# Attention sums relaid by transfers, reciprocals spread by products, new tail order, scores in front of the maxima's products

**Profile.** The page is one execution under the profiler, slowest core; times in us unless marked ns, Lnnn a source line. Parts: engine busy times, 40 slices in busy tenths (PEclk is TensorE's granted clock), DMA queues, the critical chain, the costliest instruction groups (busy, mean ns, idle before and its releaser), DMA issues.

```text
span 264.1 us, 5805 instructions
## 1 busy us (share of the span) xinstructions
PE 245.4 (93%) x2288; PEld 180.7 (68%) x2288; DVE 186.6 (71%) x433; ACT 158.2 (60%) x266; POOL 82.1 (31%) x94
## 2 busy tenths in 40 slices
PE   6899979998999989999999998997989999999992
PEld 6885457666777867877787786774755877666661
DVE  2746897588878988988897799789486584345303
ACT  2553356675678557566856756666666384774650
POOL 7592494933106225110620005001013733013000
PEclk9999979999999999999999999999999999999998
DMA  6867693303302120330212033000000000002204
GB/s 209 190 251 245 213 249 124 123 10 122 122 2 106 54 92 11 119 124 0 105 56 95 13 117 122 2 2 5 2 2 0 2 1 2 1 2 79 79 2 159
DMA packets 16766, 21.25 MB, mean 80 GB/s; under 512 B 3283, under 2 KB 10387, under 8 KB 16739
## 3 DMA queue, kind: packets, MB, share of 16 engines
q1 hardware_dynamic: 16307, 20.88, 24.2%
q10 hardware_dynamic: 432, 0.00, 0.1%
HBM read 5.77 MB, written 2.10 MB: 30 GB/s over the span
## 4 chain that ended last, share of the span: by engine, by line
PE 68%; DVE 15%; ACT 8%; issue 5%; POOL 2%; DVEq 0%; ACTq 0%; POOLq 0%
PE bank L814 20%; PE bank L876 8%; PE mx L851 7%; PE bank L992 5%; PE sc L863 4%; DVE smax L408 4%; PE bank L935 3%; PE bank L820 3%; ACT probs L633 3%; PE bank L899 3%; PE mx L981 2%; PE bank L906 2%; PE sc L981 2%; DVE x1n L380 2%; DVE stats L369 2%
## 5 line engine op out<-in xcount | busy, mean ns | idle before, releaser
L633 ACT ACTIVATE probs<-sc 128x1024 f32<-128x1024 f32 x64 | 65.4, 1023 | 40.6 <-PE sc L863 39.4
L408 DVE TENSOR_REDUCE smax<-mx 128x4 f32<-128x1024 f32 x60 | 73.1, 1218 | 12.3 <-PE mx L851 11.8
L275 POOL TENSOR_TENSOR var_eps<-mv,eps 128x2 f32<-128x2 f32 (+1 forms) x20 | 4.0, 198 | 143.8 <-DVE mv L374 143.7
L876 PE MATMUL bank<-probs,v 128*32 128x256 f32 x512 | 34.3, 385 | 0.1
L851 PE MATMUL mx<-ks,qs 64*128 64x256 f32 x240 | 30.2, 330 | 3.5 <-DVE smax L408 3.2
L851 PEld LDWEIGHTS mx<-ks,qs 64*128 64x128 f32 x240 | 17.9, 184 | 17.9 <-issue 8.5
L863 PE MATMUL sc<-qs,ks 64*128 64x256 f32 x256 | 26.7, 286 | 0.4 <-ACT probs L633 0.2
L863 PEld LDWEIGHTS sc<-qs,ks 64*128 64x128 f32 x256 | 19.7, 186 | 2.3 <-ACT probs L633 1.3
L876 PEld LDWEIGHTS bank<-probs,v 128*32 128x32 f32 x512 | 13.4, 109 | 10.5 <-issue 1.2
L992 PE MATMUL bank<-probs,u_sb 128*64 128x256 f32 x128 | 17.3, 391 | 0.2 <-ACT probs L690 0.2
L277 POOL TENSOR_TENSOR rstd<-var_eps,minus_half 128x2 f32<-128x2 f32 (+1 forms) x20 | 15.4, 770 | 1.6
(11 more groups left out here) (168 smaller groups left out, 611.2 us busy)
## 6 DMA issues: line engine op xcount, KB each, us to landing
qs<-q_h SPq DMA_DIRECT2D x16, 256.0 KB
ks<-k_h SPq DMA_DIRECT2D x16, 256.0 KB, 2.5
qs<-q_l SPq DMA_DIRECT2D x8, 256.0 KB
ks<-k_l SPq DMA_DIRECT2D x8, 256.0 KB, 2.4
out_y<-xres SPq DMA_DIRECT2D x8, 256.0 KB, 2.3
xres<-in_x SPq DMA_DIRECT2D x1, 1280.0 KB, 6.8
cbuf<-in_ctx SPq DMA_DIRECT2D x1, 960.0 KB, 9.3
xres<-in_x SPq DMA_DIRECT2D x3, 256.0 KB, 3.2
```

Of the source, the lines that this page charges most:

```text
L408: dve.tensor_reduce(smax[:, c, :, :, i].rearrange("p t j -> p j t"), scored[:, :].rearrange("p (j t n) -> p j t n", j=2, t=NT), AX.X, ALU. ...
L633: act.activation(probs[g % 2][:, p % 2 * 2:p % 2 * 2 + 2], sc[:, :].rearrange("p (j t n) -> p j t n", j=2, t=NT), ACT.Exp, scale=SCALE).th ...
L876: last = pe.matmul(chunks(4)[j * W:(j + 1) * W, g % 2], vsb[b % 3][:, t, HG * g + j], probs[g % 2][:, j, t], start=t == 0, stop=t == NT - ...
```

**Old kernel.**

| what | us |
|---|---|
| median of 3 runs (lowest to highest) | 266.79 (265.99 to 266.92) |
| the profiled execution, its time | 265.94 |
| the profiled execution, its span | 264.1 |
| TensorE (PE) busy | 245.4 (93%) |
| VectorE (DVE) busy | 186.6 (71%) |
| ScalarE (ACT) busy | 158.2 (60%) |
| one maximum over 1024 columns on VectorE, L408 | 1.218, 64 times |
| the product by the reciprocals, L425, 256 columns | 0.425, 16 times |
| the low part of the turned sums, L390, 512 columns | 0.692, 8 times |
| two reciprocals of 16 columns from PSUM, L423, idle before them | 4.1 in all |

**Task.**

```python
def attn(x, Wq, bq, Wk, bk, Wv, bv, Wo, bo):            # 16 heads of 16, scores / 4
    scores = jnp.einsum('bhqd,bhkd->bhqk', q, k) / np.sqrt(Dh)
    ctx = jnp.einsum('bhqk,bhkd->bhqd', jax.nn.softmax(scores, axis=-1), v)
    return ctx.transpose(0, 2, 1, 3).reshape(B, S, H * Dh) @ Wo.T + bo
def xattn(passage, ctx, mask):                           # keys and values from ctx (8, 120, 256)
    Up, Uq = relu(passage @ U_w.T), D_param[0] * relu(ctx @ U_w.T)
    return softmax(where(mask, -inf, Up @ Uq^T), axis=2) @ ctx
def ffn(x):
    return (gelu((x @ U1) @ V1 + b1) @ U2) @ V2 + b2
x = x + attn(layernorm(x), ...)
x = x + xattn(layernorm(x), ctx_1024, mask_BxS2_bk1)
x = x + ffn(layernorm(x))
```

**Change tried.** The values lie in the even columns of each head's 32, with the denominator's one in column 1, so that a transfer can pick every second row of the sums: two transfers for each half of a sequence's heads put the sums into 128 channel rows (`att_sum`) and the 16 denominators into 16 rows (`den`). VectorE inverts these 16 rows of 256 columns, splits the result into two parts, and TensorE multiplies the parts with a fixed matrix of ones (`spread`), which repeats each reciprocal over its head's 16 rows. VectorE multiplies sums and reciprocals, and the output projection runs on the product as a plain float product with unsplit weights (their rows reordered on the host). In every place of a turn the scores of `late` now stand in front of the maxima's products of `mid`, the turn of the second normalised rows and all of `prev`'s work move about a turn later, and the tail has a new order: it begins with the turning of the second normalised rows of sequence 5.

```diff
+            def place_attention(b, half):
+                wait(sp, att_ok, b)
+                sp.wait_ge(av_out, 2 * b + half + 1)
+                groups = slice(2 * half, 2 * half + 2)
+                sp.dma_start(att_sum[:, half], att_raw[0:P:2, groups]).then_inc(att_in[half], 16)
+                sp.dma_start(den[half * HC:(half + 1) * HC], att_raw[1:P:W, groups]).then_inc(den_in[half], 16)
...
+                if post is not None:
+                    place_attention(post, 1)
...
-                    for level in range(2):
-                        stack(project, "q", level)
+                    for n in "qk":
+                        for level in range(2):
+                            stack(project, n, level)
+                    if late is not None:
+                        place_attention(late, 0)
                     place_max(mid, 0)
-                    for level in range(2):
-                        stack(project, "k", level)
-                elif mid is not None:
-                    place_max(mid, 0)
+                else:
+                    if late is not None:
+                        place_attention(late, 0)
+                    if mid is not None:
+                        place_max(mid, 0)
...
+                pool.memset(vsb[i][:, :, :, 1:2], 1.0).then_inc(v_init, 1)
...
-            def attention_normed(p, banks):
-                for t in range(NT):
-                    rows = bank[banks[t]].rearrange("p (h w) -> p h w", w=W)
-                    dve.wait_ge(att_ps, NT * p + t + 1)
-                    dve.reciprocal(att_rec[:, t], rows[:, :, DH]).then_inc(att_rc, 1)
-                    dve.wait_ge(att_rc, NT * p + t + 1)
-                    dve.tensor_tensor(att[:, t].rearrange("p (h w) -> p h w", w=DH), rows[:, :, 0:DH],
-                                      att_rec[:, t, :, None].to_broadcast([P, H, DH]), ALU.mult).then_inc(att_ok, 1)
+            def reciprocals(p):
+                for half in range(NC):
+                    dve.wait_ge(den_in[half], 16 * (p + 1))
+                dve.reciprocal(rec[:], den[:]).then_inc(rec_ok, 1)
+                dve.wait_ge(rec_ok, p + 1)
+                if p == 0:
+                    dve.wait_ge(spread_zero, 2)
+                wait(dve, bc_ps, p)
+                dve.tensor_copy(rec_parts[0:H], rec[:]).then_inc(rec_h, 1)
+                dve.wait_ge(rec_h, p + 1)
+                dve.tensor_tensor(rec_parts[W:W + H], rec[:], rec_parts[0:H].bitcast(F32), ALU.subtract).then_inc(rec_l, 1)
+
+            def attention_normed(p, t):
+                for half in range(NC):
+                    dve.wait_ge(att_in[half], 16 * (p + 1))
+                wait(dve, proj_ps, p)
+                dve.wait_ge(bc_ps, p + 1)
+                dve.tensor_tensor(att[:], att_sum[:], chunks(t), ALU.mult).then_inc(att_ok, 1)
...
-                    if p == 1 and prev is not None:
-                        post_mask(prev, 6)
                     if mid is not None:
                         maximum(mid, p)
-                    if p == 0 and project is not None:
-                        low_part(5, xT, xT_h, xT_l, project)
...
-                    if p == (4 if s == 1 else 0) and s + 1 < B:
-                        project_stats(s + 1)
-                    if p == 1 and post is not None:
-                        attention_normed(post, (6, 7))
+                    if s == 1 and p == 3:
+                        project_stats(2)
+                    if p == 0:
+                        if project is not None:
+                            low_part(5, xT, xT_h, xT_l, project)
+                        if prev is not None:
+                            norm_apply(1, prev + 1, x1[prev % 2], x1n, NT)
                     if p == 2:
+                        if prev is not None:
+                            low_part(6, x1T, x1T_h, x1T_l, prev)
                         if project is not None:
                             for c in range(NC):
                                 biased_low(project, "q", c, 5, qp, bq)
-                        if prev is not None:
-                            post_sum(prev)
+                    if p == 3:
                         if post is not None:
-                            low_part(7, attT, attT_h, attT_l, post)
-                    if p == 3:
+                            reciprocals(post)
                         if mid is not None:
                             split_max(mid, 0)
-                        if prev is not None:
-                            post_add(prev, 6)
-                    if p == 4 and post is not None:
-                        first_sum(post, 7)
+                    if p == 4:
+                        if post is not None:
+                            attention_normed(post, 6)
+                        if 1 < s < B - 1:
+                            project_stats(s + 1)
...
                     if p == 5:
                         if project is not None:
                             for c in range(NC):
                                 biased_low(project, "k", c, 5, kp, bk)
-                        if post is not None:
-                            norm_apply(1, post + 1, x1[post % 2], x1n, NT)
+                        if prev is not None:
+                            post_mask(prev, 7)
                     if p == 6:
                         if post is not None:
-                            low_part(7, x1T, x1T_h, x1T_l, post)
...
-                    if p == 7 and mid is not None:
-                        split_max(mid, 1)
-
-            post_mask(LAST - 2, 5)
-            attention_normed(LAST - 1, (6, 7))
+                            first_sum(post, 6)
+                        if prev is not None:
+                            post_sum(prev)
+                    if p == 7:
+                        if mid is not None:
+                            split_max(mid, 1)
+                        if prev is not None:
+                            post_add(prev, 7)
...
+                act.activation(vsb[b % 3][:, :, :, 0:W:2], bank[t].rearrange("p (t h w) -> p t h w", t=NT, w=DH), ACT.Copy).then_inc(v_ok, 1)
...
-            def attention_turned(p, t):
-                pe.wait_ge(av_out, 2 * p + 2)
+            def spread_reciprocals(p, t):
+                if p == 0:
+                    pe.wait_ge(spread_ok, 1)
+                pe.wait_ge(rec_l, p + 1)
+                for c in range(NC):
+                    last = pe.matmul(chunks(t)[:, c], spread[:, c], rec_parts[:], start=True, stop=True)
+                last.then_inc(bc_ps, 1)
+
+            def post_proj(p, t):
+                pe.wait_ge(att_ok, p + 1)
                 for k in range(NT):
-                    for g in range(NG):
-                        last = pe.transpose(bank[t[k]][:, g * P:(g + 1) * P], att_raw[:, g, k * P:(k + 1) * P], ident[:])
-                    last.then_inc(att_ps, 1)
-
-            def post_attT(p, t):
-                pe.wait_ge(att_ok, NT * (p + 1))
-                to_channels(t, att, NT).then_inc(attT_ps, 1)
-
-            def post_proj(p, t):
-                if p == 0:
-                    pe.wait_ge(w_low["wo"], 1)
-                pe.wait_ge(attT_l, p + 1)
-                project_tokens(t, "wo", attT).then_inc(proj_ps, 1)
+                    for c in range(NC):
+                        last = pe.matmul(chunks(t)[:, k], att[:, c, k * P:(k + 1) * P], wo[:, c], start=c == 0, stop=c == NC - 1)
+                last.then_inc(proj_ps, 1)
...
+                    if late is not None:
+                        scores(late, p)
                     if mid is not None:
                         max_scores(mid, p)
-                    if late is not None:
-                        scores(late, p)
                     if p == 0:
                         if post is not None:
                             attend(post, NG - 1)
-                        if prev is not None:
-                            wait(pe, v_ok, min(s, B))
-                            post_xs(prev, 6)
                         if late is not None:
                             if late == 0:
-                                pe.wait_ge(uq_relu, 2 * NC)
-                            max_turned(late, 1, 7)
+                                context_keys(1, 1, (4, 7))
+                                pe.wait_ge(v_ok, 2)
+                            if post is not None and post > 0:
+                                pe.wait_ge(x1_ok, post)
+                            pe.wait_ge(mT_ok[0], late + 1)
+                            max_turned(late, 1, 6)
 ...
                     if p == 1:
                         if project is not None:
                             pe.wait_ge(xT_l, project + 1)
                             project_rows(5, "wq", xT).then_inc(ps["q"], 1)
-                        if post is not None:
-                            pe.wait_ge(v_ok, min(s, B))
-                            if prev is not None:
-                                pe.wait_ge(xs_max, prev + 1)
```

(241 more changed lines are left out.)

218 lines of the change are left out of this document (102 added, 116 removed).

**Outcome.** The kernel now needs 2.5% more time.

The changed kernel takes 272.93 us (median of 4 runs, 271.09 to 273.69) against 266.39 us before (265.75 to 266.92). The ratio is 1.0251 with a 95% interval of 1.0212 to 1.0289: 2.5% slower, above the upper end of the predicted range.

A forecast was written before the change was run, and what follows sets the result against it. TensorE was taken as the bound (busy 21.37 of 21.50 us); 4.4 to 7.8 us saved over eight batches, taken as 6, less about 1 for waits, from 266.4 us gave 261.8 us, range 256 to 268.5.

The forecast's parts named there:

- The work taken off TensorE: Transposes and output projection on TensorE: replacing them saves 0.55 to 0.97 us per batch, 4.4 to 7.8 over eight, taken as 6.
- The size of the reciprocal: New VectorE reciprocal of 256 columns on 16 rows: 2.0 us by slope, or 0.4 if growth is mostly the PSUM read.
- The prediction's slope from 2 to 16 columns: VectorE reciprocals grow from 149 to 251 ns, 7.3 ns per column, which would make the new one 2.0 us.
- 2.0 or 0.4: The two lengths in us given for the new VectorE reciprocal: by the slope, or if most growth is the PSUM read.
- Load taken for the limit: VectorE's work per turn: 18.1 to 19.7 us of about 20.7, said to be close to a limit, not over it.
- waits at the new places: Waits where work was moved in the turn: said to take back about 1 us of the 6 saved.
- The prediction's own rival: Reciprocal of 2.0 us delays spreading, next maximum and normalisation; TensorE waits 1.3 us per turn, 10 in all: 271 us; slower 0.22.
- The clock: TensorE in the stretch from 128 to 149.5 us: taken at full clock, with no loss priced.
- The transfers: Transfers of the changed kernel: said to have some three places to land and hide, with no cost priced.
- Scores in front of the maxima's products: Order of products in each place: no term of its own; products moved between turns were said to change no sum.

**Why the prediction was wrong.**

The forecast was 261.8 us (256 to 268.5), against 266.4 before; 272.9 were measured. The main cause of the slowdown is the reciprocal of 16 rows of 256 columns, 1.73 us on VectorE, in a series that TensorE waits for. With a copy of 0.27 us in its place, which leaves the division out, the kernel takes 260.7 us instead of 272.9, which is 2% faster than the kernel before; with that copy and the same reciprocal done on other data, at a place of the turn where VectorE had been idle for 1.1 us, it takes 262.6 us. So about 10 of the 12 us come from its position and 2 from its load. The profiled spans of the changed kernel and of the copy are 13.7 us apart (271.9 and 258.2): 8.1 of it are the waits for this series (9.5 against 1.4), and up to 5.1 the three stretches of 3.4 us at half clock that the one profile has and the other has not. The first of the three, near the start, stands in the profile of the kernel before as well and is not the reciprocal's. The moved work and the new tail were not undone one by one, but they stay in these runs, which are faster than the kernel before, so they do not carry the slowdown.

**The work taken off TensorE: right for the products, less in the turn.** The forecast was 0.55 to 0.97 us per sequence. In one turn, counted from the start of one product to the start of the next, the two groups of transposes and the old projection took 0.97 + 0.53 + 1.68 = 3.18 us; the spreading and the plain float projection take 0.40 + 1.92 = 2.32. That is 0.86 us, 6.9 over eight. Not all of it reached the turn: TensorE's busy time in it fell from 22.62 to 22.29 us, and to 22.06 with the copy, so by 0.33 to 0.56 us, at the forecast's lower end or below it. With the copy and the maxima's products in front of the scores again, as before the change, the kernel takes 258.1 us against 266.9, which is more than these products explain; where the rest comes from was not taken apart.

**The size of the reciprocal: nearly right.** The prediction's slope from 2 to 16 columns gave 2.0 us, and it measured 1.73, a copy of the same size 0.27. The range "2.0 or 0.4" was the right question, and the central figure should have been worked out from its upper end: the slope was the only measurement at hand. By the Trainium skill, page "VectorE: DVE Perf Modes", section "First, the fixed hardware budget", a reciprocal runs through an iterative divide with a repeat count of 8. At the 0.96 GHz that the page's section "Specifications" states, and if each repeat took a cycle, 256 columns would take an estimated 2.1 us; the trace shows 1.73, (1727 - 149) / 254 = 6.2 ns for each further column, so the estimate is too high and the measurement decides.

**Load taken for the limit: the step that failed.** The prediction held VectorE's 18 to 20 us against a turn of 20.7 us, called it "close to a limit, not over it", and let waits at the new places take back about 1 us in all. The sum of the load was not the question. A real turn was 22.76 us and became 23.55, so VectorE, busy 20.52 us in it, stood idle for 3 us. But denominators, reciprocal, two parts, spreading, multiplication and the turn of the maxima go to and fro between VectorE and TensorE, with a maximum of 1.22 us before and another in the middle. TensorE's waits at the two ends of this series were 5.4 and 4.1 us, 9.5 in place of 1, and more than the 6.9 us that the products could save. The prediction's own rival had this, with 1.3 us of waiting per turn and 271 us; its price was close (9.5 us over eight sequences is 1.2 each), but it went into the smaller chance, 0.22 for slower.

**The clock: missed.** The prediction took full clock for granted. Twice, after TensorE had waited in this series (busy 2.04 of 4 us, 1.61 of 3), its granted clock fell to the lower level for 3.4 us, at most 1.7 us of lost work each. With the copy the profile shows no such drop. With the reciprocal in the series and the maxima's products first there are two again, and behind one wait of the changed kernel there was none, so these runs show that drops follow such waits, but not which wait brings one. The Trainium skill, page "TensorE: Matmul & The Clock Gate", section "Part 1: The HAM clock gate", describes such a gate with two levels, set by how busy the engine has been; this trace agrees as far as the 0.50 behind the two waits goes.

**The transfers: right.** Those of the sums landed 2.0 us after their issue (for those of the denominators the profile gives no time), and VectorE never stood idle for them before a reciprocal (0.0 us).

**Scores in front of the maxima's products: given no price, wrong.** In the kernel before, this order alone moves nothing that can be told (265.5 against 266.7 us). In the changed kernel, putting the maxima first again gives 268.7 instead of 272.9 us, and with the copy 258.1 instead of 260.7. So the order costs 2.5 us in the new arrangement with the copy and 4.3 with the reciprocal; the 1.8 us between the two are less than the 3.2 us by which the runs with the reciprocal and the maxima first differ among themselves (267.1 to 270.3), so it is not shown that the two causes strengthen each other. Its mechanism is not settled.

**What to carry to other kernels.**

An operation added to an engine that was not full was paid here mostly by where it stands (10 of 12 us) and little by its share of the load: write out the series from its input to the next product that needs it, with all that the engine has to finish first in program order, and compare that with the work the waiting engine has in the meantime. Look at the shape before moving a slow operation: the kernel before inverted the same 4096 denominators as two reciprocals of 128 x 16 in 2 x 0.25 us, and relaying them to 16 x 256 made that 1.73 us. And a slope between two rows is a better central value than the hope that it will flatten.

**What was not expected of the hardware.**

A reciprocal on VectorE took 149 ns for 128 x 2 and 1727 ns for 16 x 256, 6.2 ns for each further column, while a copy of 16 x 256 took 269 ns. Short waits can cost twice: behind two stretches with waits of at most 1.6 us each (TensorE busy 2.04 of 4 us, and 1.61 of 3) the clock was granted at half for 3.4 us; behind a third (1.72 of 3) it was not.
